# Cross-attention pass 1: another split of the score units over ScalarE, VectorE and GpSimd

**Trace summary.** One profiled execution on the slowest core, in us unless ns is written; L12 is line 12 of the kernel. 1 busy time (PEld: TensorE's weight loads), 2 busy tenths in 40 slices (PEclk: granted clock), 3 DMA queues, 4 the chain that ended last, 5 costly groups with the idle time before them and its releaser, 6 DMA issues. The chain is left out here.

```text
span 2755.3 us, 40383 instructions
## 1 busy us (share of the span) xinstructions
PE 2470.3 (90%) x12553; PEld 1194.1 (43%) x12553; DVE 2248.7 (82%) x1721; ACT 2067.2 (75%) x2263; POOL 164.1 (6%) x143
## 2 busy tenths in 40 slices
PE   6999999989999995999999999999999975949595
PEld 3555555545555542333333333333333322733272
DVE  3799999989999996988998899989898979170386
ACT  3788888868888884887888788888888862439276
POOL 1111111101111100000000000000000011000100
PEclk9999999999999996999999999999999987979798
DMA  4343333333433333465455455454554442047000
GB/s 175 117 157 114 126 145 129 117 113 126 151 123 120 126 120 86 119 169 121 117 128 122 121 117 129 122 122 117 127 122 116 117 124 101 0 152 154 20 1 31
DMA packets 156577, 317.83 MB, mean 115 GB/s; under 512 B 15440, under 2 KB 15696, under 8 KB 154960
## 3 DMA queue, kind: packets, MB, share of 16 engines
q1 hardware_dynamic: 155984, 312.85, 39.4%
q0 software_dynamic: 528, 4.19, 0.4%
HBM read 199.42 MB, written 117.57 MB: 115 GB/s over the span
## 5 line engine op out<-in xcount | busy, mean ns | idle before, releaser
L780 ACT ACTIVATE a_pr<-a_sps 128x1024 f32<-128x1024 f32 x1024 | 994.8, 1024 | 196.8 <-PE a_sps L683 179.3
L820 DVE TENSOR_TENSOR a_total<-a_pr,a_total 128x2048 f32<-128x2048 f32 x440 | 1008.7, 2292 | 114.9 <-ACT a_pr L780 79.8
L368 ACT ACTIVATE c_copied<-c_sps 128x1024 bf16<-128x1024 f32 x640 | 628.6, 1025 | 177.0 <-PE c_sps L430 118.8
L683 PE MATMUL a_sps<-a_qs,a_ks 98*128 98x512 f32 x2048 | 620.1, 425 | 30.8 <-DMA a_ks<-keys_low 21.1
L683 PEld LDWEIGHTS a_sps<-a_qs,a_ks 98*128 98x128 f32 x2048 | 348.1, 190 | 509.1 <-ACT a_pr L780 437.9
L696 PE MATMUL a_ops<-a_pr,a_v 128*32 128x512 f32 x4096 | 549.0, 608 | 0.3 <-ACT a_pr L780 0.3
L468 DVE TENSOR_REDUCE c_direct<-c_sps 128x2 f32<-128x1024 f32 x384 | 465.3, 1219 | 64.4 <-PE c_sps L430 64.2
L430 PE MATMUL c_sps<-c_kh,context_qh 32*128 32x512 f32 x2048 | 332.9, 503 | 40.2 <-ACT c_copied L368 19.5
L477 DVE TENSOR_TENSOR c_top<-c_copied,c_top 128x2048 bf16<-128x2048 bf16 x300 | 364.5, 1215 | 3.8 <-ACT c_copied L368 0.2
L404 PE MATMUL c_pps<-context_parts,context_wk 128*128 128x512 f32 x1152 | 336.0, 418 | 14.7 <-DVE c_kl L462 8.2
L410 PE MATMUL c_pps<-context_wv,context_parts 128*128 128x512 f32 x1152 | 336.9, 419 | 0.0
(11 more groups left out here) (193 smaller groups left out, 1288.9 us busy)
## 6 DMA issues: line engine op xcount, KB each, us to landing
a_ks<-keys_high SPq DMA_DIRECT2D x256, 256.0 KB, 3.8
keys_high<-c_kh SPq DMA_DIRECT2D x32, 1024.0 KB, 4.4
keys_low<-c_kl SPq DMA_DIRECT2D x32, 1024.0 KB, 6.7
values<-c_vs SPq DMA_DIRECT2D x32, 1024.0 KB, 8.5
a_ks<-keys_low SPq DMA_DIRECT2D x128, 256.0 KB, 4.6
a_v<-values SPq DMA_DIRECT2D x128, 256.0 KB, 2.7
context_cx<-in_context SPq DMA_DIRECT2D x32, 768.0 KB, 4.4
a_qs<-queries_high SPq DMA_DIRECT2D x16, 256.0 KB
```

The source lines that it names most:

```text
L368: act.activation(copied[:, a // 2 % 2, a % 2, :], s_ps[SLOTS[n]][:, :, :].rearrange("p e k -> p (e k)"), ACT.Copy).then_inc(s_copied, 1)
L683: last = pe.matmul(s_ps[SLOTS[u]][:, e, :], ks[:, s, j, t * P:(t + 1) * P], qs[:, r, j, :], start=True, stop=True)
L780: act.activation(pr[:, u % NP, :, :], s_ps[SLOTS[u]][:, :, :], ACT.Exp).then_inc(exp_done, 1)
L820: dve.tensor_tensor(to, unit, to, ALU.add).then_inc(summed, 2)
```

**Starting point.**

| what | us |
|---|---|
| time, median of 3 runs (lowest, highest) | 2757.78 (2755.41, 2759.02) |
| the profiled execution: its own time, its span | 2757.15, 2755.3 |
| busy over the whole span: PE, DVE, ACT, POOL | 2470.3, 2248.7, 2067.2, 164.1 |
| busy in 600 to 750 us (pass 1): PE, DVE, ACT, POOL | 145.28, 140.02, 124.66, 19.28 |
| granted PE clock in 600 to 750 us | 1.00 of full speed |
| evacuations by ACT, mean of one: keys, values; high part of the context | 0.685, 0.604; 1.477 |
| low keys by DVE, mean of one | 0.744 |
| fold of one batch on DVE: three halvings, two reduces | 5.49, 2.82, 1.49; 2.29, 0.68 |

**Computes.**

```python
q = x @ Wq.T + bq            # x: 2 x 512 x 512 (layer-normed)
k = context @ Wk.T + bk      # context: 2 x 8192 x 384
v = context @ Wv.T + bv
attn = softmax(einsum('bihd,bjhd->bhij', q, k) * SCALE)   # 16 heads of 32
out = einsum('bhij,bjhd->bihd', attn, v) @ Wo.T + bo
```

**Modification.** Of the 32 units of a chunk ACT copies 24, and DVE reduces the other 8. DVE evacuates every second piece of the values. POOL makes the high part of the context, in three pieces (the first by a multiplication by one, the others by a copy), instead of ACT in one. The slots of the score ring are laid out over two chunks. The low pieces of POOL start after other merges. The fold reduces all 24 copied units together and puts them into place with six small copies.

```diff
     def high_part(self, act, i, s):
         act.wait_ge(self.loaded[s], (i + 1) * 16)
-        act.activation(self.parts[0][:, s, :, :], self.cx[:, s, :, :], ACT.Copy).then_inc(self.high_split, 1)
+        act.activation(self.parts[0][:, s, :, :], self.cx[:, s, :, :], ACT.Copy).then_inc(self.high_split, KC)
...
+    def high_piece(self, pool, s, k, one):
+        to, full = self.parts[0][:, s, k, :], self.cx[:, s, k, :]
+        piece = pool.tensor_tensor(to, full, one.broadcast_to(full.shape), ALU.mult) if k == 0 else pool.tensor_copy(to, full)
+        piece.then_inc(self.high_split, 1)
...
-        BY_ACT = [n % PAIRS == 0 or n // PAIRS % TPS == TPS - 1 for n in range(NS)]
+        BY_ACT = [n % PAIRS == 0 or n // PAIRS % 2 == 1 for n in range(NS)]
...
-        SLOTS = [(n + 2) % 3 for n in range(NS)]
+        SLOTS = [n % 3 for n in range(2 * NS - 1)] + [1]
         MERGES = NA // 2
-        QUIET = (3, 4, 5)
+        QUIET = (1, 4, 7)
...
             @block.gpsimd
...
-                        pool.wait_ge(context.high_split, i * 2 + (s + 3))
+                        pool.wait_ge(v_done, (i * 2 + (s + 1)) * TPC)
+                        pool.wait_ge(context.loaded[s], (i + 2) * 16)
+                        pool.wait_ge(merged, (i * 2 + s) * MERGES + MERGE_CREDIT)
                         for k in range(KC):
+                            context.high_piece(pool, s, k, one[:, :])
+                        for k in range(KC):
                             pool.wait_ge(merged, (i * 2 + s) * MERGES + (QUIET[k] + 1 + MERGE_CREDIT))
-                            context.low_piece(pool, s, k)
+                            context.low_piece(pool, i * 2 + (s + 2), s, k)
...
             @block.scalar
...
-                            if y == 0:
-                                evacuate(i, s, 2 * G - 1)
-                            elif y % 2 == 0 and exists(left, 1):
+                            if y and y % 2 == 0 and y % 8 and exists(left, 1):
                                 evacuate(i + s, 1 - s, y // 2 - 1)
-                            if y == 1 and exists(left, 2):
-                                act.wait_ge(v_done, (c + 1) * TPC)
-                                context.high_part(act, i + 1, s)
...
             @block.tensor
...
-                    tenant = max(k for k in range(-NS, n) if SLOTS[k % NS] == SLOTS[n])
+                    tenant = max(k for k in range(-NS, n) if SLOTS[(s * NS + k) % (2 * NS)] == SLOTS[s * NS + n])
...
             @block.vector
...
+                def odd_values(i, s, t):
+                    c = i * 2 + s
+                    if t == 1:
+                        dve.wait_ge(v_stored[s], i * 16)
+                    dve.wait_ge(v_done, c * TPC + (t + 1))
+                    dve.tensor_copy(vs[:, s, :, t, :], p_ps[1][:, :].rearrange("p (g d) -> p g d", g=G)).then_inc(v_copied, 1)
...
                         for y in range(CYCLES):
+                            if y == 0:
+                                odd_values(i, s, 3)
+                            elif y == 8 and exists(left, 1):
+                                odd_values(i + s, 1 - s, 1)
...
+                        merge_direct(c, s, cb == 0)
                         while ready < MERGES:
                             merge(c, ready, cb == 0)
                             ready += 1
-                        merge_direct(c, s, cb == 0)
```

More of the change, by code:

```diff
@@ L109, in high_part, with low_piece @@
         act.wait_ge(self.loaded[s], (i + 1) * 16)
-        act.activation(self.parts[0][:, s, :, :], self.cx[:, s, :, :], ACT.Copy).then_inc(self.high_split, 1)
+        act.activation(self.parts[0][:, s, :, :], self.cx[:, s, :, :], ACT.Copy).then_inc(self.high_split, KC)
     def low_part(self, pool, c, s):
-        pool.wait_ge(self.high_split, c + 1)
+        pool.wait_ge(self.high_split, (c + 1) * KC)
         pool.tensor_tensor(self.parts[1][:, s, :, :], self.cx[:, s, :, :], self.parts[0][:, s, :, :].bitcast(F32),
                            ALU.subtract).then_inc(self.low_split, KC)
-    def low_piece(self, pool, s, k):
+    def high_piece(self, pool, s, k, one):
+        to, full = self.parts[0][:, s, k, :], self.cx[:, s, k, :]
+        piece = pool.tensor_tensor(to, full, one.broadcast_to(full.shape), ALU.mult) if k == 0 else pool.tensor_copy(to, full)
+        piece.then_inc(self.high_split, 1)
+    def low_piece(self, pool, c, s, k):
+        pool.wait_ge(self.high_split, c * KC + (k + 1))
         pool.tensor_tensor(self.parts[1][:, s, k, :], self.cx[:, s, k, :], self.parts[0][:, s, k, :].bitcast(F32),
@@ L243, in project_context @@
         CYCLES = NS // 2
-        BY_ACT = [n % PAIRS == 0 or n // PAIRS % TPS == TPS - 1 for n in range(NS)]
+        BY_ACT = [n % PAIRS == 0 or n // PAIRS % 2 == 1 for n in range(NS)]
         NA, ND = sum(BY_ACT), NS - sum(BY_ACT)
-        SLOTS = [(n + 2) % 3 for n in range(NS)]
+        SLOTS = [n % 3 for n in range(2 * NS - 1)] + [1]
         MERGES = NA // 2
-        QUIET = (3, 4, 5)
+        QUIET = (1, 4, 7)
         bk = m.sb("bk", [P, G])
+        one = m.sb("one", [P, 1])
         kh = m.sb("kh", [P, 2, G, CH], F32R)
@@ L258, in project_context @@
         top_direct = m.sb("top_direct", [P, ND, 2])
-        mx = m.sb("mx", [P, B, G, PAIRS, TPS, 2])
+        mx = m.sb("mx", [P, B, G, 2, 3, 2])
         mx_rows = m.sb("mx_rows", [P, B * NH * TPS])
@@ L265, in project_context @@
         s_ps = [m.ps(f"sps{i}", [P, 2, CH]) for i in range(3)]
-        bk_loaded = m.sem("bk_loaded")
+        bk_loaded, one_set = m.sem("bk_loaded"), m.sem("one_set")
         low_split = context.low_split
@@ L332, in _ @@
             def _(pool):
+                pool.memset(one[:, :], 1.0).then_inc(one_set, 1)
+                pool.wait_ge(one_set, 1)
                 with pool.Fori(0, B * NCH // 2 - 1) as i:
                     for s in range(2):
-                        pool.wait_ge(context.high_split, i * 2 + (s + 3))
+                        pool.wait_ge(v_done, (i * 2 + (s + 1)) * TPC)
[3 more added lines that the diff above has]
+                            context.high_piece(pool, s, k, one[:, :])
                         for k in range(KC):
                             pool.wait_ge(merged, (i * 2 + s) * MERGES + (QUIET[k] + 1 + MERGE_CREDIT))
-                            context.low_piece(pool, s, k)
+                            context.low_piece(pool, i * 2 + (s + 2), s, k)
             @block.scalar
@@ L361, in evacuate, with copy_scores @@
                                        ACT.Copy).then_inc(v_copied, 1)
-                def copy_scores(c, n):
+                def copy_scores(c, s, n):
                     a = by_act(n)
@@ L367, in copy_scores @@
                         act.wait_ge(merged, c * MERGES + (a // 2 - 1 + MERGE_CREDIT))
-                    act.activation(copied[:, a // 2 % 2, a % 2, :], s_ps[SLOTS[n]][:, :, :].rearrange("p e k -> p (e k)"),
+                    act.activation(copied[:, a // 2 % 2, a % 2, :], s_ps[SLOTS[s * NS + n]][:, :, :].rearrange("p e k -> p (e k)"),
                                    ACT.Copy).then_inc(s_copied, 1)
                 act.wait_ge(bk_loaded, 16)
-                for u in range(2 * G - 1):
-                    evacuate(0, 0, u)
+                for u in range(2 * G):
+                    if u % 4 != 3:
+                        evacuate(0, 0, u)
                 for b in range(B):
@@ L379, in chunk @@
                                 if BY_ACT[n]:
-                                    copy_scores(c, n)
-                            if y == 0:
-                                evacuate(i, s, 2 * G - 1)
-                            elif y % 2 == 0 and exists(left, 1):
+                                    copy_scores(c, s, n)
+                            if y and y % 2 == 0 and y % 8 and exists(left, 1):
                                 evacuate(i + s, 1 - s, y // 2 - 1)
-                            if y == 1 and exists(left, 2):
-                                act.wait_ge(v_done, (c + 1) * TPC)
-                                context.high_part(act, i + 1, s)
                     every_chunk(act, b, chunk, 2)
@@ L429, in scores @@
                         rows = slice((pair * 2 + e) * HD, (pair * 2 + e + 1) * HD)
-                        last = pe.matmul(s_ps[SLOTS[n]][:, e, :], qh[rows, b * G + g, q * P:(q + 1) * P],
+                        last = pe.matmul(s_ps[SLOTS[s * NS + n]][:, e, :], qh[rows, b * G + g, q * P:(q + 1) * P],
                                          kh[rows, s, g, :], start=True, stop=True)
@@ L446, in _ @@
                     every_chunk(pe, b, chunk, 2)
-                pe.wait_ge(mx_turned, B)
+                pe.wait_ge(mx_turned, 6 * B)
                 pe.transpose(s_ps[0][:, 0, 0:P], mx_rows[:, :], ident[:, :]).then_inc(row_done, 1)
@@ L467, in reduce_scores @@
                     dve.wait_ge(s_done, c * NS + (n + 1))
-                    dve.tensor_reduce(direct[:, s, d, :], s_ps[SLOTS[n]][:, :, :], AX.X, ALU.max).then_inc(s_reduced, 1)
```

(16 more changed lines are left out.)

**Effect.** Slower: a run takes 1.4% more time than it did.

| what | before | after |
|---|---|---|
| time, us, median (lowest, highest), measured together | 2758.4 (2755.41, 2764.22) | 2798.83 (2796.23, 2799.59) |
| ratio to the kernel before, 95% interval | | 1.0142 (1.0124 to 1.016) |
| span of the profiled execution, us | 2755.3 | 2796.7 |
| busy in a stretch of pass 1 (750 to 900 us): PE, DVE, ACT, POOL | 145.39, 140.44, 124.66, 19.27 | 141.96, 129.98, 125.92, 30.03 |
| one chunk of pass 1 | 30.02 | 31.33 |

The kernel became slower by 40 us. Pass 1 alone lost 49.8 us, and the attention pass, whose code is the same, took 11.8 us less (1161.7 against 1173.5); the rest of the kernel took 3 us more. DVE is less busy than before in pass 1, ACT hardly more, and PE waits for both.

What follows compares the result with a forecast made beforehand. No engine was the plain limit: PE needed 26.8 us of a 30.02 us chunk and lost 3.2 in a ring of waits. Stalls of 3.4 to 3.5 gave 2758 + 8 + 3 = 2769, stated as 2766 us, range 2728 to 2788.

Steps and rivals of the forecast that it cites:

- The direction: Whole kernel: faster 0.36, same 0.16, slower 0.48, with 2766 us predicted.
- This 1 us less: VectorE, each chunk of pass 1: four reduces (1.219 us) off, two merges (1.215) and two value evacuations (0.6 each) added.
- four times a chunk instead of twice: 4 x 0.65 = 2.6 us: Pass 1: every fourth pair of units has reduce, merge, then a copy waiting for the merge two pairs ago; 2.6 us.
- The chunk's end: VectorE, chunk's end: five operations in a row free the first reduce's slot some 0.8 us late, more every second chunk.
- The stalls of before: Pass 1, old kernel: PE loses 3.2 us a chunk; the new stalls were put at 3.4 to 3.5 us instead.
- the ring of reduce, merge and copy: Pass 1: VectorE reduces and merges, ScalarE's copy waits for that merge, PE for the copy; PE loses 3.2 us.
- GpSimd's high part: GpSimd, pass 1: making the high part fits beside the reduces and costs nothing.
- The fold: Fold: 24 units instead of 20, about 5 us more over two batches, less what the last chunk saves.
- The strongest way to the other side: Pass 1: copies run ahead, merges' waits vanish, chunk falls 1 us, 32 in all, to 2731 us; faster overall 0.36.

**Why the prediction was wrong.**

**The direction.** The prediction held slower for the likeliest outcome, at 0.48, and put the time at 2766 us (2728 to 2788). It was slower, but by 40 us instead of 8: 2798.8 us.

**The main cause.** With 24 of 32 units copied and 8 reduced, every group of four cycles has VectorE do a reduce, two merges and the low keys in a row, and PE's next key products wait for the last of these; the reduce of the next group waits for PE. That loop is 7.71 us long and comes four times a chunk, where PE's own work for a group is 6.70 us. With the first merge moved ahead of the reduce, and nothing else changed, the time fell from 2798.8 to 2718.9 us. With the old split put back and the other parts left, it was 2738.4 us. That run has the smaller fold of before as well; 54 of its 60 us lie in the chunks. So it is the split together with the order of VectorE's program that costs, and not the amount of work: VectorE was busy 129.98 us of 150, with chunks of 31.33 us, which is 27.1 us a chunk, 1 us less than before (140.44 of 150, with chunks of 30.02: 28.1 us). This 1 us less is what was forecast.

**The step that failed: "four times a chunk instead of twice: 4 x 0.65 = 2.6 us."** This was the sum's term for the wait in which VectorE reduces, then merges, ScalarE's copy waits for that merge and PE for the copy. The place and the count were right: ScalarE's copies waited for a merge 34 times in under eight chunks (300 to 540 us), where it had been 16 times in eight. The 0.65 us was read off the first unit that waits in the kernel before (a pair of units that took 2.20 us instead of 1.56), and taken for the stall of the whole loop. Behind the same merge hang two longer ways back to PE. One goes through the second merge and the low keys, 7.71 us. The other goes through ScalarE's three copies in a row, of which PE misses the first and also the third, 7.67 us when the low keys were put ahead of the second merge. Each stall is thus 1.0 us, and four are 4.0 us instead of 2.6. This is the larger part of the miss. For pass 1 the sum had 11 us (8 for the chunks, 3 for the folds and the last chunk), and 49.8 us were measured. Of the 39 us between them the wrong stall makes 1.4 us a chunk, 43 us over 31 chunks; the chunk's end (below) gave 0.3 us a chunk, 9 us, back, and the last 5 us are at the folds and the last chunk.

**The chunk's end.** Predicted: 0.8 us, more in every second chunk, for merge, low keys, merge, value copy and reduce in a row. Measured: 31.33 - 4 x 7.71 = 0.49 us. A third buffer for the copied pairs took it down to 30.92 - 30.84 = 0.08 us. The ring over two chunks and the value evacuation by VectorE (0.683 us, estimated as 0.6) were not what cost: with the old split they stayed in, and the kernel took 20 us less than the kernel before, against 24 us less for the one that had only the high part moved. With the old split, then, they cost 4 us at most; beside the new split they were not taken out alone.

**The stalls of before.** The prediction set its sum for the new stalls against 3.2 us that PE lost in each chunk before. The measured new loss is 31.33 - 26.8 = 4.5 us, so 1.3 us more a chunk. It also put all 3.2 us down to the ring of reduce, merge and copy. The timeline of the kernel before has only two such pairs of units in a chunk (610.57 and 625.14 us), 0.63 us each. Of the other 1.9 us, 0.55 follow ScalarE's high part, behind which the copy that PE needs comes late:

```profile
602.93 1.48 ACT L110 ACTIVATE context_parts<-context_cx 128x1536 fp32r<-128x1536 f32 x1
...
604.31 1.02 ACT L368 ACTIVATE c_copied<-c_sps 128x1024 bf16<-128x1024 f32 x1
604.82 1.05 PE L430 MATMUL c_sps<-c_kh,context_qh 32*128 32x512 f32 x4
```

There four score matmuls take 1.05 us instead of 0.50. A further 0.8 us lies at the chunk's end and 0.3 us at a wait for the low keys, and the rest in small pieces.

**GpSimd's high part.** The prediction said that it fits beside the reduces and costs nothing. Within the chunks that held: a merge took 1.218 us and a reduce 1.221, as before (1.215 and 1.219). At the fold between the two batches it did not. The Trainium skill, page "SBUF — State Buffer", section "Who interferes with whom", says that a VectorE instruction with two SBUF inputs contends with a GpSimd instruction that reads SBUF. The trace agrees: within the chunks the pieces ran beside reduces, which read PSUM, and nothing was longer. In the fold between the batches they ran beside the halvings, which have two SBUF inputs: GpSimd's first piece took 7.41 us instead of 1.04, its two copies 5.82 instead of 1.17, and VectorE's three halvings 12.75 instead of 11.74. Where an experiment let a merge (two SBUF inputs) meet the pieces, it took 1.66 us instead of 1.22. What the prediction did not see is that taking 1.48 us off ScalarE is a gain in itself: done alone, it shortened pass 1 by 10.9 us, 0.4 us a chunk, most of the 0.55 us above.

**The fold.** Predicted 5 us more over two batches, less about 2 us that the last chunk would save. The halvings and reduces take 3.3 us more in the first fold, 1.0 of it where GpSimd ran beside them, and 2.3 us more in the second: 5.5 us, as forecast (6.2 with the small copies). But the last chunk, which has no projections left, saved nothing: from its store of the high keys to the start of the fold it took 31.1 us instead of 27.8. Why it did was not tested.

**Outside pass 1.** Nothing in the prediction looked beyond the pass. The attention pass, unchanged in code, became 11.8 us shorter, and two stalls of ScalarE that only the kernel before has were gone: 9.1 us of its idle time that nothing in the trace released, after which PE ran for some us at the lower of its two clock levels (0.50 granted in 1527 to 1531 us, 1.00 before). Pass 1 alone lost 49.8 us. So it was luck that the forecast missed by only 33 us; without the gain outside pass 1 it would have been some 12 us more.

**The strongest way to the other side.** The prediction named it as copies that run ahead so far that the waits for merges vanish, with 2731 us. The condition was not met by the change. A third buffer for the copied pairs brought it about: no copy of ScalarE waited for a merge any more (300 to 540 us). Yet the time was 2777.7 us, since the loop through the second merge and the low keys stayed at 7.71 us; so the condition as stated was not enough. With the third buffer and the low keys made ahead of the second merge it was 2706.9 us, and the chunk 28.47 us, 1.5 us under the kernel before instead of the 1 us that was forecast. The low keys moved alone gave 2797.0 us: with two loops of nearly one length, cutting one shows only the other. The Trainium skill, page "Perfetto Trace Analysis", section "Optimization Strategy", takes gaps that repeat as a sign that buffers may be too few; here PE's gap repeated every 7.71 us, and the runs agree in half: the buffer was one of two things to change.

**What to carry to other kernels.**

When engines go round in a fixed order, find every way from an instruction back to itself and add up each one to its end; a stall seen at the first waiter can be less than what the whole loop costs (0.65 us against 1.0 us here), and the rows of the old kernel show only the loops that bind there. Taking work off a busy engine gains nothing if what is left lands behind the instruction that the others wait for, and one instruction moved by one place (a merge whose data lay ready, ahead of a reduce whose data did not) may be worth more than the rebalancing. If one edit of a suspected wait gives nothing, try it with the rival's edit before dropping it, and look at stages that were not touched as well, as their time may move too.

**What the runs showed of the hardware.**

**A merge beside a GpSimd piece.** With the merge ahead of the reduce, the first merge of a chunk fell on GpSimd's high part. The timeline of that kernel:

```profile
701.97 1.16 POOL L120 CAST context_parts<-context_cx 128x512 fp32r<-128x512 f32 x2
702.55 1.66 DVE L495 TENSOR_TENSOR c_top<-c_copied,c_top 128x2048 bf16<-128x2048 bf16 x1
```

The merge took 1.66 us instead of 1.22: it began 0.58 us before the GpSimd copies ended (703.13) and became 0.44 us longer. The reduce beside the same pieces, which reads PSUM, took 1.22 us as always. In the longer meeting of the kernel after, at its first fold, both sides lost: GpSimd's multiplication, begun 0.04 us after VectorE's halving of 6.56 us, took 7.41 us instead of 1.04, and the second halving took 4.08 us where it takes 3.36 us in the second fold, with GpSimd idle.

**Stalls in a pass whose code is the same.** The kernel before had four idle times of ScalarE in its attention pass, 9.1 us, that nothing in the trace released, and 34 packets on an instruction queue instead of 24 or 25; that pass took 1173.5 us in it and 1161 to 1164 us in all the others. That the supply of instructions is the cause is not shown. Edits to an earlier pass went with a change of about 0.4% of the kernel's time in a later one that they did not touch.
